# DLRM tower with two cross layers: second tile gathered and split in two parts, its X^T through two banks, and the last dense layer weighted on VectorE

## The edit

- The second tile's gathers count on two semaphores, 18 gathers for the first part and 8 for the second. The first part is split from `h` = 14 on, the second at `h` = 22 and 23.
- The second tile's 16 transposes are issued together at `h` = 25, eight into each of two banks; ScalarE drains one half and VectorE the other.
- In the lead, the first tile's first split comes ahead of `prepare_mlp` on ScalarE; on VectorE its splits are put between the one-hot builds, and `prepare_mlp` comes after the drain of X^T.
- In the last dense layer, VectorE multiplies the two halves of the hidden layer by their weights and adds them; one matmul with a column of ones then sums over the partitions, where two matmuls with the weights stood.

```diff
-FIRST_PARTS = ((0, 20), (20, NCORE))
+FIRST_PARTS = (((0, 20), (20, NCORE)), ((0, 18), (18, NCORE)))
+SECOND_SPLIT_AT = ((14, 15, 16, 17), (22, 22, 23, 23))
+SECOND_XT_AT = 25
...
+        ONES = sb("ONES", [P, 1])
...
-        gathered_first = sem("first_part_gathered")
+        gathered_first = [sem(f"first_part_gathered{t}") for t in range(2)]
...
             own = 16 * sum(picked(k) for k in range(t % 2, t + 1, 2))
-            return own - 16 * FIRST_PARTS[0][1] if t % 2 == 0 else own
+            return own - 16 * FIRST_PARTS[t % 2][0][1]
         def parts(t):
-            return FIRST_PARTS if t == 0 else ((0, 16), (16, picked(t)))
+            return FIRST_PARTS[t] if t < 2 else ((0, 16), (16, picked(t)))
-        def split_at(n):
-            return LATE_SPLIT_FROM if n < 2 else SPLIT_FROM
+        def split_at(n, k):
+            if n == 0:
+                return SECOND_SPLIT_AT[k]
+            if n == 1:
+                return LATE_SPLIT_FROM + k, LATE_SPLIT_FROM + k, LATE_SPLIT_FROM + 2, LATE_SPLIT_FROM + 3
+            return SPLIT_FROM + k, SPLIT_FROM + k, SPLIT_FROM + 2 + k, SPLIT_FROM + 3 + k
...
 # GpSimd
-                    ).then_inc(gathered_first if t == 0 and f < FIRST_PARTS[0][1] else gathered[t % 2], 16)
+                    ).then_inc(gathered_first[t] if t < 2 and f < FIRST_PARTS[t][0][1] else gathered[t % 2], 16)
...
 # ScalarE
             def first_part(t, k):
-                if t == 0 and k == 0:
-                    act.wait_ge(gathered_first, 16 * f1)
+                if t < 2 and k == 0:
+                    act.wait_ge(gathered_first[t], 16 * f1)
...
             copy_extra(0)
+            first_part(0, 0)
+            second_part(0, 0)
             prepare_mlp()
-            for k in range(len(FIRST_PARTS)):
-                first_part(0, k)
-                second_part(0, k)
+            first_part(0, 1)
+            second_part(0, 1)
             drain_xt(0, 0)
...
-                        if n + 1 < NT and h == split_at(n) + k:
+                        if n + 1 < NT and h == split_at(n, k)[0]:
                             first_part(n + 1, k)
-                        if n + 1 < NT and h == split_at(n) + 2 + (k if n >= 2 else 0):
+                        if n + 1 < NT and h == split_at(n, k)[2]:
                             second_part(n + 1, k)
...
-                    if n + 1 < NT and h in XT_AT:
+                    if 1 <= n and n + 1 < NT and h in XT_AT:
                         drain_xt(n + 1, XT_AT.index(h))
+                    if n == 0 and h == SECOND_XT_AT + 1:
+                        drain_xt(1, 0)
...
 # VectorE
+                if m == 4:
+                    dve.wait_ge(m_drained, place(c, 4) + 1)
+                    nc.vector.tensor_scalar(M2[:, 0, :], M2[:, 0, :], WT3[:, 0:1], None,
+                                            op0=ALU.mult).then_inc(m_scaled, 1)
+                if m == 5:
+                    dve.wait_ge(m_drained, place(c, 5) + 1)
+                    dve.wait_ge(m_scaled, 2 * c + 1)
+                    nc.vector.scalar_tensor_tensor(M2[:, 0, :], M2[:, 1, :], WT3[:, 1:2], M2[:, 0, :],
+                                                   op0=ALU.mult, op1=ALU.add).then_inc(m_scaled, 1)
...
-            for j in range(KT):
+            first_rest(0, 0)
+            for j in range(2):
                 build_extra(1, j)
+            last_part(0, 0)
+            for j in range(2, KT):
+                build_extra(1, j)
+            first_rest(0, 1)
+            last_part(0, 1)
+            drain_second_half(0)
             prepare_mlp()
-            for k in range(len(FIRST_PARTS)):
-                first_rest(0, k)
-                last_part(0, k)
-            drain_first_xt()
...
+                    if n == 0 and h == SECOND_XT_AT:
+                        drain_second_half(1)
...
 # TensorE
-                    pe.wait_ge(m_drained, place(c, 5) + 1)
-                    for q in range(TOP2 // P):
-                        last = MM(out[0:1, :], WT3[:, q:q + 1], M2[:, q, :], start=(q == 0), stop=(q == 1))
-                    last.then_inc(m_filled, 1)
+                    pe.wait_ge(m_scaled, 2 * c + 2)
+                    MM(out[0:1, :], ONES[:, :], M2[:, 0, :], start=True, stop=True).then_inc(m_filled, 1)
...
-                if n + 1 < NT and h in XT_AT:
+                if n == 0 and h == SECOND_XT_AT:
+                    pe.wait_ge(oh_copied, 4)
+                    pe.wait_ge(ohx_copied, 2)
+                    pe.wait_ge(part_l, 4)
+                    turn_x(1, 0)
+                    turn_x(1, 1, turna)
+                if 1 <= n and n + 1 < NT and h in XT_AT:
```

More of the change, by code:

```diff
@@ L245, in dlrm @@
         m_high, m_low = sem("mlp_hidden_high"), sem("mlp_hidden_low")
+        m_scaled = sem("mlp_output_weighted")
         m_filled, m_drained = sem("mlp_filled"), sem("mlp_drained")
@@ L351, in _ @@
             sp.dma_start(WT2S[:, :, :], wt2.rearrange("(t p) m -> p t m", p=P)).then_inc(s_w, 16)
-            sp.wait_ge(s_zero, 1)
+            sp.wait_ge(s_zero, 2)
             for r in (HH, LH, HL):
@@ L359, in _ @@
             sp.dma_start(W1[:, :, :], w1t.rearrange("q (f h) -> q f h", h=HID)).then_inc(s_w1, 16)
-            sp.wait_ge(s_zero, 4)
+            sp.wait_ge(s_zero, 5)
             for n in range(NT):
@@ L632, in last_part, with drain_second_half @@
                    X3[:, :, 1, f0:f1], ALU.subtract).then_inc(part_l, 1)
-            def drain_first_xt():
-                dve.wait_ge(xt_filled, 2)
-                nc.vector.tensor_copy(XT[:, 0, :, 8:16],
+            def drain_second_half(t):
+                dve.wait_ge(xt_filled, 2 * t + 2)
+                nc.vector.tensor_copy(XT[:, t, :, 8:16],
                                       turna[0:NSPLIT, :].rearrange("p (d b) -> p b d", b=P)).then_inc(xt_drained, 1)
@@ L705, in _ @@
             nc.vector.memset(WTDS, 0.0).then_inc(s_zero, 1)
+            nc.vector.memset(ONES[:, :], 1.0).then_inc(s_zero, 1)
             nc.vector.memset(X1[:, :, 0, F:FX].bitcast(F32), 1.0).then_inc(s_zero, 1)
@@ L760, in _ @@
                     for k in range(2):
-                        if n + 1 < NT and h == split_at(n) + k:
+                        if n + 1 < NT and h == split_at(n, k)[1]:
                             first_rest(n + 1, k)
-                        if n + 1 < NT and h == split_at(n) + 3 + (k if n >= 2 else 0):
+                        if n + 1 < NT and h == split_at(n, k)[3]:
                             last_part(n + 1, k)
```

## What the kernel has to compute

```python
e = jnp.stack([tbl_0[ids[:, 0]], ..., tbl_38[ids[:, 38]]], axis=1)     # 2048 x 39 x 16
x0 = h = e
outs = []
for W in (W0, W1):                                                    # 128 outputs each
    Wr = W[:, :, 0].reshape(Hout, 39, Hk)
    h = jnp.einsum('bfd,bqd,hfq->bhd', x0, h, Wr)
    outs.append(h)
z = jnp.sum(jnp.concatenate(outs, axis=1), axis=2)                     # 2048 x 256
h = jnp.concatenate([z, dense_ctx], axis=1)                           # 2048 x 272
h = jnp.maximum(h @ W_top1 + b_top1, 0.0)                             # 512
h = jnp.maximum(h @ W_top2 + b_top2, 0.0)                             # 256
y = h @ W_top3                                                        # 2048 x 1
```

## Baseline

| | before |
|---|---|
| median of three runs | 873.43 us |
| the profiled execution | 872.3 us |
| its span | 870.5 us |
| TensorE matmul busy | 807.8 us (93%) |
| VectorE busy | 597.2 us (69%) |
| ScalarE busy | 525.8 us (60%) |
| GpSimd busy | 559.6 us (64%) |
| granted TensorE clock over the span | 0.996 |

### Its profile

One profiled execution on the slowest core, in us unless ns is written; L12 is line 12 of the kernel. 1 busy time (PEld: TensorE's weight loads), 2 busy tenths in 40 slices (PEclk: granted clock), 3 DMA queues, 4 the chain that ended last, 5 costly groups with the idle time before them and its releaser, 6 DMA issues.

```text
span 870.5 us, 15687 instructions
## 1 busy us (share of the span) xinstructions
PE 807.8 (93%) x5830; PEld 652.0 (75%) x5830; DVE 597.2 (69%) x947; ACT 525.8 (60%) x1061; POOL 559.6 (64%) x485
## 2 busy tenths in 40 slices
PE   0377899999999999999999999999999999999998
PEld 0344568787878888787878787878788887878885
DVE  3877885858686877767686858586868777583221
ACT  2444565757566675758474757576666757574634
POOL 5777787877878787878787877878787850000000
PEclk9999999999999999999999999999999999999999
DMA  8141012121211111111111121212121101000000
GB/s 246 35 148 47 5 28 40 22 47 19 50 14 38 26 31 33 32 36 28 39 29 39 24 45 21 47 17 51 15 47 17 31 8 50 15 22 15 20 1 0
DMA packets 36986, 32.17 MB, mean 37 GB/s; under 512 B 16955, under 2 KB 33611, under 8 KB 36654
## 3 DMA queue, kind: packets, MB, share of 16 engines
q1 hardware_dynamic: 21114, 24.86, 9.7%
q0 software_dynamic: 15392, 3.97, 6.1%
q10 hardware_dynamic: 404, 2.34, 0.9%
HBM read 20.61 MB, written 0.01 MB: 24 GB/s over the span
## 4 chain that ended last, share of the span: by engine, by line
PE 70%; DVE 7%; POOL 6%; SPq 5%; issue 4%; ACT 4%; DMA 3%; ACTq 0%
PE side_b L883 14%; PE acc L830 8%; PE acc L832 8%; PE acc L831 8%; PE ring L811 7%; POOL X L390 6%; SPq L334 5%; DVE ZL L619 3%; PE side_a L877 2%; DMA XB<-X 2%; DVE OH L647 2%; PE side_c L846 2%; PE side_b L877 2%; PE side_c L838 2%; PE side_b L879 2%
## 5 line engine op out<-in xcount | busy, mean ns | idle before, releaser
L390 POOL DMA_INDIRECT X<-tbl,idx x481 | 559.4, 1163 | 152.1 <-issue 146.3
L405 ACT ACTIVATE Z<-ring 128x512 f32<-128x512 f32 (+1 forms) x416 | 248.9, 600 | 105.8 <-PE ring L803 57.6
L611 DVE CAST ZH<-Z 128x1024 fp32r<-128x1024 f32 x192 | 134.2, 699 | 152.9 <-ACT Z L405 151.1
L619 DVE TENSOR_TENSOR ZL<-Z,ZH 128x1024 fp32r<-128x1024 f32 x192 | 233.8, 1218 | 1.8
L830 PE MATMUL acc<-ZH,W0H 128*128 128x512 f32 x384 | 222.3, 579 | 10.1 <-DVE ZL L619 10.0
L883 PEld LDWEIGHTS side_b<-G,W 128*128 128x128 f32 x1248 | 153.5, 192 | 7.4 <-ACT G L465 0.2
L811 PE MATMUL ring<-XT,SEL 117*128 117x512 bf16 x384 | 155.4, 407 | 0.8 <-ACT Z L405 0.8
L883 PE MATMUL side_b<-G,W 128*128 128x128 f32 x1248 | 154.2, 275 | 0.0
L832 PE MATMUL acc<-ZH,W0L 128*128 128x512 f32 x384 | 152.3, 396 | 0.0
L831 PE MATMUL acc<-ZL,W0H 128*128 128x512 f32 x384 | 151.5, 395 | 0.0
L830 PEld LDWEIGHTS acc<-ZH,W0H 128*128 128x128 f32 x384 | 76.1, 198 | 22.5 <-DVE ZL L619 20.3
(11 more groups left out here) (127 smaller groups left out, 1056.1 us busy)
## 6 DMA issues: line engine op xcount, KB each, us to landing
XB<-X SPq DMA_DIRECT2D x512, 20.0 KB
idxb<-sids SPq DMA_DIRECT2D x16, 512.0 KB, 4.0
X<-tbl,idx POOLq DMA_INDIRECT x481, 5.1
W<-w1t SPq DMA_DIRECT2D x1, 2496.0 KB, 9.0
G<-w ACTq DMA_DIRECT2D x1, 1472.0 KB, 15.6
idxb_extra<-xids SPq DMA_DIRECT2D x1, 960.0 KB, 20.8
G<-sel SPq DMA_DIRECT2D x1, 526.5 KB
WT2S<-wt SPq DMA_DIRECT2D x1, 512.0 KB, 8.6
```

The costliest lines, as they stand in the source:

```text
L390: nc.gpsimd.indirect_dma_start(out=X[:, t % 2, f * D:(f + 1) * D], out_offset=None, in_=tables[f], in_offset=bass.IndirectOffsetOnAxis(ap= ...
L405: A(Z[0:rows, zslots(g).start + k, :], ring[u % BANKS][0:rows, :], ACT.Square).then_inc(z_done, 1)
L611: nc.vector.tensor_copy(ZH[:, slots(g), :], Z[:, zslots(g), :]).then_inc(zh_done, 1)
L619: TT(ZL[:, slots(g), :], Z[:, zslots(g), :], ZH[:, slots(g), :].bitcast(F32), ALU.subtract).then_inc(zl_done, 1)
```

## On the chip

Run time stayed within half a per cent, down by 0.29%.

The changed kernel takes 870.91 us (median of 20 runs, 867.38 to 873.41) against 873.26 us (median of 20 runs, 870.95 to 874.80) before: a ratio of 0.9971, 95% interval 0.9963 to 0.998. That is 2.35 us faster, where 7.5 us were forecast. The profiled execution took 868.91 us, its span is 867.1 us (870.5 before). TensorE is busy for 805.9 us (807.8), VectorE for 606.6 us (597.2).

What follows compares the result with a forecast made beforehand. TensorE was taken to bound the kernel almost throughout, so gains come only where it waits or sheds work. The terms 5.5 - 1.2 + 0.4 + 2.8 = 7.5 us gave 866.0 us, range 862.5 to 869.5.

Steps and rivals of the forecast that it cites:

- ScalarE's 5.31 us wait at the second tile: Second tile's start: without ScalarE's wait for the last gather, first sums come at about 85.5 instead of 91.10; gain 5.5 us.
- The two half steps that the forecast put at full clock: Second tile, after the sixteen transposes at 83: two half steps at full clock, then its sums at about 85.5.
- The third tile gives back 1.2 us: Third tile: last gather lands near 116, first split would come at 115.3 instead of 120.81; 1.2 us taken off.
- its way to slower: Third tile's gathers retake the shift, a stall halves the clock (2.4 us), VectorE delays dense network: about 875 us; slower 0.03.
- The reordered lead saves about 0.4 us: Lead, first tile: reordering saves about 0.4 us, since the first tile's last gather still bounds it.
- The last dense layer saves 2.8 us: Dense network, seventh unit: one matmul takes half of four passes' 1.88 us; three chunks save 2.8 us.
- three matmul halves of 0.94: Seventh unit in the three chunks inside a stretch where TensorE is full: 3 x 0.94 = 2.8 us saved.
- nothing in the last chunk: Dense network's last chunk: a VectorE pass of about 0.7 us stands in for the saved matmul, so no gain.

## Afterwards

### Why the prediction was wrong

The forecast was 866.0 us, 7.5 us under the time before, in a range of 862.5 to 869.5; measured were 870.91 us. The direction was right, the size was not, and the time lies outside the range.

The main cause: what the change wins at the second tile isn't kept. The gathers of the first three tiles run in one unbroken row on GpSimd, and the third tile cannot begin until the 78th has landed, at about 119 us, whatever is won ahead of it. In the changed kernel with a big load on SyncE held back, leaving out six of the third tile's 26 gathers took the time from 869.3 us to 866.0: the wait there, with the half rate that follows it, costs 3.3 us. Without the change the same six gathers were worth nothing (ratio 1.0002). The second cause is that the reordered lead lets that big load collide with the first tile's last gather; with the load held back and all gathers in, the changed kernel took 869.3 us instead of 870.9, with intervals that overlap. The two steps together are 4.9 us, twice what was gained. That they end at the forecast's own 866.0 us is chance: that kernel leaves out gathers that the forecast had counted in. They are differences of medians, and one execution need not show both: in the trace of the changed kernel with the old last dense layer put back the load came first, the first sums came 3.4 us late, and the third tile then had no wait.

Point by point:

- *ScalarE's 5.31 us wait at the second tile starves TensorE, and splitting its gathers ends that: 5.5 us.* The mechanism was right: the second part's split starts at 79.41 without a wait, and the second tile's sums start 5.7 us earlier in the trace (85.42 for 91.10). That the size came out as well is in part luck. The first tile's sums were already 1.6 us ahead, where 0.4 had been forecast for the lead, and TensorE lost about 1.4 us that the forecast had not. The added split on VectorE (0.64 us at 71.05, right ahead of the operation that TensorE waits for) goes with a longer wait of TensorE, 1.43 us for 1.01, and the next matmuls run at half rate (0.63 us each, for 0.40). From the end of that wait to the next lookups it took 3.17 us (72.88 to 76.05), and 1.74 before (73.08 to 74.82). The two half steps that the forecast put at full clock had it: 1.00 from 80 to 88 us. The change, and then the kernel before:

```profile
72.88 0.80 PE L858 MATMUL acc<-ZH,W0H 128*128 128x512 f32 x1 [1.43 <-DVE ZL L632]
...
73.90 0.63 PE L860 MATMUL acc<-ZH,W0L 128*128 128x512 f32 x1
```

```profile
73.08 0.50 PE L830 MATMUL acc<-ZH,W0H 128*128 128x512 f32 x1 [1.01 <-DVE ZL L619]
...
73.64 0.40 PE L832 MATMUL acc<-ZH,W0L 128*128 128x512 f32 x1
```

- *The third tile gives back 1.2 us, since its last gather is issued at 111.85 and lands near 116.* This step failed, by a miscount. The row at 111.85 in the trace of before is the 76th gather; the last of the third tile is the 78th, at 115.15. In the changed kernel it is issued at 115.89 for 1.65 us, and ScalarE gets its data at 118.99. ScalarE would have gone on at about 115.6, as forecast (115.3). Of 5.7 us ahead at the second tile's first sums 2.2 were left at the third's: 3.5 us lost, where 1.2 had been taken off. The forecast had a loss of this kind and size only in its way to slower, its least likely case.
- *The reordered lead saves about 0.4 us; the first tile's last gather still bounds it.* This step failed too: it took the landing of that gather as given. Where the gather is issued first, the lead gains 0.9 to 1.6 us (first sums at 47.26 and, in two kernels with the load held back, 47.69 and 47.92, for 48.85). Where SyncE's load of 2.5 MB is issued some 0.15 us ahead of it, the lead loses 2.9 to 3.4 us (51.76 and 52.27, in the two traces of kernels with the new lead in which that happened). The reason stands in a line that the change doesn't touch: the load waits for the first split part, and the change makes that part earlier. The Trainium skill, page "DMA: Bandwidth & Descriptors", section "Queues, rings and completion order", says that the write which signals a DMA's completion lands only after every earlier write of the same DMA engine, across its queues. The traces agree in direction: the load took 8.8 to 9.3 us from issue to landing, and ScalarE had the data of the gather behind it 6.4 and 6.8 us after the gather's issue, where it took 2.3 to 2.5 us with the gather first. That this rule is the reason was not tested.
- *The last dense layer saves 2.8 us: three matmul halves of 0.94, and nothing in the last chunk.* Right in kind, too large: 2.1 us in the traces; with this part of the change alone the kernel took 871.42 us, 1.5 us under the kernel before, ratio 0.9985 (0.9971 to 1.0). The first of the three saved 0.3 us only (24.4 us from the first to the second such unit before, 24.1 after): TensorE, earlier now, then waits 0.47 us for the last tile's data from a DMA. The second saved 0.9, the third and the last together 1.0. In the last chunk the matmul's saving and VectorE's 0.75 us thus came out about even, as forecast.

Between the third tile and the dense network the traces differ by about 1 us either way: from the third tile's first sums to the first product with the last weights it took 684.4 us before and 685.4 in the change, and 684.0 to 686.2 over all eight traces. So a single trace cannot settle a microsecond there.

What stays open: in how many of its executions the changed kernel has the load ahead of the gather. There is one trace of it, with the gather first; both traces with the load first are of kernels that share its lead. The times point to a mixture without proving it: nine of the changed kernel's twenty runs were slower than the slowest of the six with the load held back (870.97 us), and with six of the third tile's gathers left out and the load not held back, five of twelve runs took 864.69 to 868.04 us and seven 870.33 to 873.00. With the load held back as well, all five took 865.55 to 867.72. The 1.6 us between the change and the run with the load held back have intervals that overlap at the edge (0.9963 to 0.998, and 0.9944 to 0.9974); the effect on the gather is shown, its mean cost is not sharp. Nor was the load separated from the small ids behind it, which moved with it.

### What to carry to other kernels

When a wait is shortened, follow the gain to the next wait that does not move with it: here a row of gathers that runs at its own pace, which took 3.3 us back. Count the instructions of such a row to the very last; two rows miscounted were 3.3 us here (111.85 to 115.15). And when a step is moved forward, look for everything elsewhere that waits for its semaphore: a load that was harmless behind the last gather cost the lead three microseconds in front of it, and only in two of three traces, so that one good trace hid it.

### What was not expected of the hardware

- A gather on GpSimd's queue, issued at 40.54 us, 0.16 us behind a 2.5 MB load on SyncE's queue, was seen at 47.31 us. Issued at 40.45 us with no load ahead of it, it was seen at 42.74 us. From issue to use that is 6.8 us against 2.3: the order of issue across two queues decided about 4.5 us.
- A wait of TensorE of 1.4 to 2.0 us was followed by some 3 to 5 us at half rate in several places: the same matmul at 0.63 us and then at 0.39. But the length of the wait did not decide it. The wait of 1.43 us at 72.88 us in the trace of the change was followed by matmuls of 0.63 us; in the trace of the change with six gathers left out, the wait at the same place was 1.44 us, and the matmuls behind it took 0.40. At the third tile, waits of 2.00 and 1.46 us were followed by half rate, and one of 1.15 us was not. The cost of such a wait was thus more than its length in some traces and not in others.

```profile
76.87 0.50 PE L863 MATMUL acc<-ZH,W0H 128*128 128x512 f32 x1 [1.44 <-DVE ZL L637]
```
